# Unread TensorE products in the twist and the refinement, and an earlier copy of the first vectors

**Trace summary.** The page is one execution under the profiler, slowest core; times in us unless marked ns, Lnnn a source line. Parts: engine busy times, 40 slices in busy tenths (PEclk is TensorE's granted clock), DMA queues, the critical chain, the costliest instruction groups (busy, mean ns, idle before and its releaser), DMA issues.

```text
span 464.0 us, 6432 instructions; the slowest of 8 cores (462.2 to 464.0 us)
## 1 busy us (share of the span) xinstructions
PE 242.7 (52%) x948; PEld 189.9 (41%) x948; DVE 423.7 (91%) x3337; ACT 161.7 (35%) x739; POOL 90.0 (19%) x169
## 2 busy tenths in 40 slices
PE   3355555555544344434233333686885850289972
PEld 1233334444433233323222222275774850279751
DVE  5999999999999999999999999998899999975766
ACT  2334343344434433333223232544252320034350
POOL 5222222222222222222322222000000000011302
PEclk9999999999999999999999999977788875559997
DMA  6400000000000000000000000000000000000001
GB/s 183 124 2 0 1 2 1 1 0 1 1 1 1 1 1 1 1 1 1 2 1 1 1 1 1 1 0 1 1 0 2 1 1 1 0 2 0 1 0 46
DMA packets 5150, 4.48 MB, mean 10 GB/s; under 512 B 466, under 2 KB 4084, under 8 KB 5108
## 3 DMA queue, kind: packets, MB, share of 16 engines
q1 hardware_dynamic: 5108, 4.08, 3.1%
HBM read 3.56 MB, written 0.52 MB: 9 GB/s over the span
## 4 chain that ended last, share of the span: by engine, by line
DVE 72%; PE 13%; POOL 6%; issue 4%; ACT 4%; POOLq 0%; DVEq 0%; ACTq 0%
DVE xrow L876 6%; DVE hc L852 6%; DVE junk_v L869 6%; POOL norm L443 5%; DVE hc L867 4%; PE bank L585 4%; DVE BQ L807 4%; DVE BQ L811 4%; ACT junk_a L299 3%; DVE hc L861 3%; DVE zt L835 3%; DVE dxs L842 2%; PE bank L592 2%; DVE upd L873 2%; DVE terms L1056 2%
## 5 line engine op out<-in xcount | busy, mean ns | idle before, releaser
L552 PE MATMUL bank<-BQ,prod 128*128 128x127 f32 (+62 forms) x252 | 86.9, 442 | 154.6 <-DVE zt L835 154.6
L552 PEld LDWEIGHTS bank<-BQ,prod 128*128 128x128 f32 x252 | 63.1, 311 | 182.9 <-DVE zt L835 181.8
L443 POOL TENSOR_TENSOR norm<-sumsq,half_col 128x1 f32<-128x1 f32 x126 | 73.1, 580 | 206.5 <-ACT junk_a L299 112.1
L301 ACT ACTIVATE junk_t<-xrow 128x126 f32<-128x126 f32 (+62 forms) x126 | 31.2, 248 | 79.1 <-DVE xrow L876 79.0
L585 PE MATMUL bank<-hid,WihT 128*128 128x128 f32 (+3 forms) x144 | 44.4, 472 | 9.6 <-DVE hid L952 8.5
L299 ACT ACTIVATE junk_a<-xrow 128x127 f32<-128x127 f32 (+62 forms) x63 | 17.8, 283 | 81.1 <-DVE xrow L876 80.0
L585 PEld LDWEIGHTS bank<-hid,WihT 128*128 128x128 f32 x144 | 32.7, 243 | 18.6 <-DVE hid L952 10.0
L335 ACT ACTIVATE gates<-bank,b_col 128x128 f32<-128x128 f32 (+3 forms) x72 | 27.6, 426 | 28.4 <-PE bank L592 22.2
L811 DVE SCALAR_TENSOR_TENSOR BQ<-xrow,upd,BQ 128x127 f32<-128x127 f32 (+62 forms) x126 | 35.4, 281 | 0.0
L876 DVE SCALAR_TENSOR_TENSOR xrow<-xrow,hc,bank 128x127 f32<-128x127 f32 (+62 forms) x126 | 35.3, 280 | 0.0
L807 DVE SCALAR_TENSOR_TENSOR BQ<-xrow,upd,BQ 128x127 f32<-128x127 f32 (+62 forms) x126 | 35.3, 280 | 0.0
(11 more groups left out here) (393 smaller groups left out, 687.4 us busy)
## 6 DMA issues: line engine op xcount, KB each, us to landing
xs<-in_x SPq DMA_DIRECT2D x2, 256.0 KB, 3.9
out<-wnat SPq DMA_DIRECT2D x4, 128.0 KB, 1.8
W_sb<-in_L_gnn_W SPq DMA_DIRECT2D x1, 192.0 KB, 3.0
Wqkv_sb<-in_L_gnn_Wqkv SPq DMA_DIRECT2D x1, 192.0 KB, 2.8
Wg_sb<-in_L_gnn_Wg SPq DMA_DIRECT2D x2, 64.0 KB
W_sb<-in_L_gnn_W SPq DMA_DIRECT2D x2, 64.0 KB, 2.7
adj_sb<-in_adj SPq DMA_DIRECT2D x1, 64.0 KB, 1.9
Wo_sb<-in_L_gnn_Wo SPq DMA_DIRECT2D x1, 64.0 KB, 2.7
```

The lines of the kernel that those rows point to most:

```text
L301: act.activation(junk_t[:, q + 1:N], xrow[k % 2][:, q + 1:N], ACT.Square, accum_out=tail[:, :])
L443: pool.tensor_tensor(norm2[:, :], sumsq4[:, :], half_col[:, :], ALU.pow).then_inc(norm_done, 1)
L552: pe.matmul(bank_y[k % 2][:, q:N], prod[:, z:z + 1].broadcast_to([N, N]), BQ[:, 0, q:N], start=True, stop=True)\
```

**Old kernel.**

- time, median of 3 runs: 465.82 us (465.71 to 466.83)
- profiled execution: 466.11 us, span of the slowest core 464.0 us
- VectorE (DVE) busy: 423.7 us, 91%
- TensorE (PE) busy: 242.7 us, 52%
- ScalarE (ACT) busy: 161.7 us, 35%
- chain that ended last: DVE 72%, PE 13%, POOL 6%, issue 4%, ACT 4%

**Task.**

```python
x = layernorm(x + L0(x, adj))       # two graph convolutions, then LSTMs over windows of 1 to 4 nodes
x = layernorm(x + L1(x, adj))
x = layernorm(x + L2(x, W, adj, bias))   # split adjacency: diagonal, upper, lower
x = layernorm(x + L3(x, adj, Wqkv, Wo))  # masked attention

def L1(features, A, W1, b1, W2, b2):
    deg = sum(A, 0) + sum(A, 1) - diagonal(A)
    d = where(deg > 0, rsqrt(deg), 0)
    _, U = eigh(d[:, None] * (diag(deg) - A) * d[None, :])
    h = relu(einsum('mn,bnd->bmd', U.T, features) @ W1 + b1)
    return einsum('nm,bmd->bnd', U, h @ W2 + b2)
```

**Patch.** At six points of the twist VectorE now counts up a new semaphore, `twist_reached`: at the upper reciprocal that segments 4, 6 and 7 issue, at the last backward ratios, at the product into AU, and at the one into from_end. TensorE waits for each in turn and issues 16, 12, 8, 10, 14 and 9 unread products, then 5 more behind `z2_done`, all of them ahead of the transpose of zt. In the refinement 2 to 6 unread products are put into each gap, and the 8 in front of the last transpose become 7. On VectorE the copy of the first vectors into U is moved ahead of the arguments of the reciprocals (rec) and of least_torn.

```diff
@@ -172,7 +172,7 @@
         gate_done, gate_read, tanh_done = sem("gate_done"), sem("gate_read"), sem("tanh_done")
         c_mul, c_done, h_done = sem("c_mul"), sem("c_done"), sem("h_done")
 
-        z2_done, root_done = sem("z2_done"), sem("root_done")
+        z2_done, root_done, twist_reached = sem("z2_done"), sem("root_done"), sem("twist_reached")
         twist_chain, sweep_chain, narrow = sem("twist_chain"), sem("sweep_chain"), sem("narrow")
         levels_set, levels_spread = sem("levels_set"), sem("levels_spread")
         width_set, diagonal_set = sem("width_set"), sem("diagonal_set")
@@ -608,14 +608,21 @@
                     pe.matmul(bank[spare][:, 0:N], ident[:, :], ident[:, :], start=True, stop=True)
 
 
+            for reached, times in enumerate((16, 12, 8, 10, 14, 9)):
+                pe.wait_ge(twist_reached, reached + 1)
+                keep_clock(times)
+            pe.wait_ge(z2_done, 1)
+            keep_clock(5)
             pe.wait_ge(vec_ready, 1)
             pe.transpose(bank[3][:, 0:N], zt[:, :], ident[:, :]).then_inc(e_ten, 1)
+            keep_clock(4)
 
             pe.wait_ge(vt_ready, 1)
             pe.matmul(bank[4][:, 0:N], QT[:, :], VT[:, :], start=True, stop=True).then_inc(e_ten, 1)
             pe.wait_ge(lam_in, 1)
             pe.matmul(bank[7][:, 0:N], ones[:, :], deg_row[:, :], start=True, stop=True).then_inc(lam_out, 1)
             pe.matmul(bank[6][:, 0:N], VT[:, :], QT[:, :], start=True, stop=True).then_inc(e_ten, 1)
+            keep_clock(2)
             for r in range(REFINE):
                 last = r == REFINE - 1
                 pe.wait_ge(rf_in, 3 * r + 1)
@@ -624,19 +631,24 @@
                     pe.matmul(bank[1][:, 0:N], U[:, :], BQ[:, 1, :], start=True, stop=True).then_inc(basis_done, 1)
                 else:
                     pe.matmul(bank[3][:, 0:N], U[:, :], U[:, :], start=True, stop=True).then_inc(rf_S, 1)
+                keep_clock(3, 5)
                 pe.wait_ge(rf_in, 3 * r + 2)
                 pe.matmul(bank[5][:, 0:N], U[:, :], AU[:, :], start=True, stop=True).then_inc(rf_C, 1)
                 if last:
                     pe.matmul(bank[3][:, 0:N], U[:, :], U[:, :], start=True, stop=True).then_inc(rf_S, 1)
+                keep_clock(2 if last else 4, 7 if last else 1)
                 pe.wait_ge(rf_gamma, r + 1)
                 if not last:
                     pe.matmul(bank[4][:, 0:N], UT[:, :], gam[:, :], start=True, stop=False)
                 pe.matmul(bank[6][:, 0:N], gam[:, :], UT[:, :], start=True, stop=False)
+                keep_clock(6 if last else 5, 7 if last else 1)
                 pe.wait_ge(rf_in, 3 * r + 3)
                 if not last:
                     pe.matmul(bank[4][:, 0:N], UT[:, :], E[:, :], start=False, stop=True).then_inc(rf_UE, 1)
                 pe.matmul(bank[6][:, 0:N], E[:, :], UT[:, :], start=False, stop=True).then_inc(rf_EU, 1)
-            keep_clock(8, 3)
+                if not last:
+                    keep_clock(2)
+            keep_clock(7, 3)
             pe.wait_ge(vec_signed, 1)
             pe.transpose(bank[4][:, 0:N], UT[:, :], ident[:, :]).then_inc(e_ten, 1)
             keep_clock(3, 3)
@@ -1168,6 +1180,10 @@
                 rp = rpoly1[:, s_, levels[0]:levels[1], :]
                 return link.mark(v.reciprocal(rp, rp))
 
+            def inverted_for_clock(s_, levels):
+                rp = rpoly1[:, s_, levels[0]:levels[1], :]
+                v.reciprocal(rp, rp).then_inc(twist_reached, 1)
+
             def ratios(d, forth, segs):
                 out = (QFB if forth else RFB)[:, d, ::1 if d == 0 else -1].rearrange("p (s t) -> p s t", t=SEG)[:, segs, :]
                 here, following = slice(1, SEG + 1), slice(2, SEG + 2)
@@ -1197,7 +1213,10 @@
                 at_terms = block_terms(0)
                 if s_ > 0:
                     link.need(at_guarded)
-                    inverted(s_ - 1, UPPER)
+                    if s_ in (SEGMENTS - 4, SEGMENTS - 2, SEGMENTS - 1):
+                        inverted_for_clock(s_ - 1, UPPER)
+                    else:
+                        inverted(s_ - 1, UPPER)
                 link.need(at_terms)
                 at_state = block_state(0)
                 if s_ >= SEGMENTS - 2:
@@ -1223,7 +1242,8 @@
             link.need(inverted(SEGMENTS - 1, (1, SEG + 2)))
             ratios(1, True, REST)
             at_forth = ratios(0, True, REST)
-            ratios(1, False, REST)
+            v.tensor_tensor(RFB[:, 1, ::-1].rearrange("p (s t) -> p s t", t=SEG)[:, REST, :], poly1[:, REST, 1:SEG + 1, 1],
+                            rpoly1[:, REST, 2:SEG + 2, 1], ALU.mult).then_inc(twist_reached, 1)
             link.need(at_forth)
             at_less = link.mark(v.tensor_tensor(gam[:, :], QFB[:, 1, :], dxs[:, :], ALU.subtract))
             ratios(0, False, REST)
@@ -1236,7 +1256,8 @@
             link.need(at_sizes)
             at_least = link.mark(v.tensor_reduce(es[:, 8:9], zt[:, :], AX.X, ALU.min))
             link.need(at_clipped)
-            v.scalar_tensor_tensor(AU[:, 1:N], RFB[:, 1, 1:N], -1.0, E_rep[:, 0:N - 1], ALU.mult, ALU.mult)
+            v.scalar_tensor_tensor(AU[:, 1:N], RFB[:, 1, 1:N], -1.0, E_rep[:, 0:N - 1], ALU.mult, ALU.mult)\
+                .then_inc(twist_reached, 1)
             link.need(at_least)
             at_smallest = link.mark(v.scalar_tensor_tensor(zt[:, :], zt[:, :], es[:, 8:9], from_end[:, :], ALU.is_le, ALU.mult))
             v.scalar_tensor_tensor(E[:, 0:N - 1], RFB[:, 0, 0:N - 1], -1.0, E_rep[:, 0:N - 1], ALU.mult, ALU.mult)
@@ -1249,7 +1270,8 @@
             v.tensor_copy(zdn[:, 0:1], onehot[:, 0:1])
             at_ends = link.mark(v.tensor_copy(zup[:, N - 1:N], onehot[:, N - 1:N]))
 
-            v.scalar_tensor_tensor(from_end[:, :], gam[:, :], 1.0, onehot[:, :], ALU.mult, ALU.mult, accum_out=es[:, 12:13])
+            v.scalar_tensor_tensor(from_end[:, :], gam[:, :], 1.0, onehot[:, :], ALU.mult, ALU.mult, accum_out=es[:, 12:13])\
+                .then_inc(twist_reached, 1)
             link.need(at_ends)
             link(v.tensor_tensor(zdn[:, :], zdn[:, :], onehot[:, :], ALU.subtract))
             link(v.tensor_tensor(zt[:, :], zdn[:, :], zup[:, :], ALU.add))
@@ -1308,13 +1330,13 @@
             v.wait_ge(e_ten, 5)
             v.tensor_copy(VT[:, :], bank[3][:, 0:N]).then_inc(vt_ready, 1)
             first_stats(0, range(1, GB))
+            v.wait_ge(e_ten, 6)
+            v.tensor_copy(U[:, :], bank[4][:, 0:N]).then_inc(rf_in, 1)
             link.need(at_lam)
             v.wait_ge(lam_out, 1)
             at_differences = link.mark(v.tensor_scalar(rec[:, :], lam_row, es[:, 16:17], GUARD, ALU.subtract, ALU.add))
             at_least = link.mark(v.tensor_scalar(least_torn, lam_row[:, N - 1:N], 8 * EPS_LAPACK / 2 ** 0.5, es[:, 15:16],
                                                  ALU.mult, ALU.mult))
-            v.wait_ge(e_ten, 6)
-            v.tensor_copy(U[:, :], bank[4][:, 0:N]).then_inc(rf_in, 1)
             norm_aggr(0, 0)
 
             v.wait_ge(rf_in, 1)
```

**Effect.** The kernel now needs 0.85% more time.

The changed kernel takes 470.17 us, the median of 5 runs, against 465.71 us for the kernel before. The first three of these five runs of the kernel before gave the 465.82 us above. The ratio is 1.0085, 95% interval 1.0067 to 1.0103; like every ratio here it comes from the undisturbed runs alone and is not the quotient of the two medians, and it leaves out a run of 476.86 us in which two cores of one die had a lower granted clock. The profiled execution took 470.22 us; its slowest core, core 1, spans 468.2 us.

The account below looks back on a forecast made before the run. TensorE's in-order queue of unread products was to hold the transpose of zt: +6.7 us, less 4.0 us from the refinement's full clock, net +2.7 us, giving 468.5 us, between 464.9 and 470.4; chance 0.74 slower.

Parts of the forecast that it names:

- the unread products put ahead of the transpose of zt do not fit: TensorE's queue before the transpose: 74 products take 16.6 us, only 11.7 us are there; 6.5 to 7 us late.
- The return of the clock: TensorE's unread products ahead of the transpose: the first 4 to 5 us run at half clock, doing half as much.
- The gain in the refinement: Transpose of zt to first aggregation product, 16.8 us before: about 4 us less with the clock up.
- the first corrected U: Refinement up to this point: about 1.0 us less, with clock up and the reciprocals' argument behind the copy.
- the second gamma: Refinement, at this point: 0.5 us less with the clock up.
- The term that came out too large: End of the refinement: 2.1 to 2.5 us less, where unread products held the last transpose after the signed vectors.
- The earlier copy of the first vectors into U: VectorE, refinement: reciprocals' argument behind the copy, counted with the clock in about 1.0 us up to first corrected U.
- The strongest way to the other side: Queue empties earlier, or signing's wait and clock give back over 7 us: about 463 us; chance of faster 0.13.

**Why the prediction was right, and what it sized wrong.**

The prediction was 468.5 us, with a chance of 0.74 for slower; the kernel took 470.17 us, ratio 1.0085. The direction and the cause held, and the size was short by 1.7 us.

**The main cause: the unread products put ahead of the transpose of zt do not fit.** zt holds the vectors that VectorE hands to TensorE, and TensorE takes its work in order. The prediction counted 74 products of 0.225 us against the 11.7 us between the first mark and the vectors, and added 2.2 us for the start at half clock. Measured: the products run without a gap from 389.38 to 408.34 us on the slowest core while the vectors could have been taken at 401.09, so the transpose is 7.25 us later behind its input than before, and VectorE stands idle for 7.09 us. On the other cores it is 6.5 to 6.9 us later. The prediction's own working ends at 409.1 us, 7.1 us after the transpose was possible at 402.0; it said 6.5 to 7 and carried 6.7 into the sum. With 38 products in place of the 74, on one chip, the kernel went from 470.09 to 462.47 us (ratio to the kernel before 1.0092 and 0.9929), and the delay was gone on every core. That is what shows the cause: the surplus alone turns a gain of 0.7% into a loss of 0.9%. Of those 7.6 us the wait is 6.5 to 7.5 us.

**The return of the clock** was put at 4 to 5.4 us of unbroken work after the start. The slowest core was granted 0.50 for about the first 4.9 us and full clock from then on; the seven others had it back after 3.3 to 4.1 us. The Trainium skill, page "TensorE: Matmul & The Clock Gate", section "What's actually happening", says that the gate is set by how busy the engine has been recently. The trace agrees: the clock rose in a stretch without a gap, and, with the refinement's unread products taken out, fell to 0.50 just before 412 us, after TensorE had been busy for 2.40 of 4 us and 1.13 of 2 us.

**The gain in the refinement was counted at 4.0 us and measured 3.48 us** on the slowest core (13.34 us from the transpose of zt to the first aggregation product, 16.82 before), 3.2 to 3.5 on all. The parts up to the signed vectors were right: 1.0 us counted up to the first corrected U and 0.5 us at the second gamma, 0.87 and 0.54 us measured, so the signing starts 11.82 us after the transpose of zt instead of 13.24. The term that came out too large is the last one, the 2.1 to 2.5 us that were to come back because the signed vectors no longer wait for the unread products in front of the last transpose. They still wait a little: from the start of the signing, which itself takes about 0.3 us, to that transpose it was 2.62 us and is 0.73, so 1.89 us came back. A further 0.17 us came from the 3 products behind it, 2.06 us together. The sum of 4.0 us had also taken the upper end of that term.

**A term was missing from the sum: 1.34 us on the slowest core alone**, from the first aggregation product to TensorE's last product (37.98 us, 36.64 before). Its clock was at 0.66 on the mean from 445 to 450 us, while the seven other cores kept full clock and 36.6 us. The time is that of the slowest core: without the dip this one would have ended at 466.9 us and the next, at 467.0, would have set it, so 1.2 us of the dip are paid. When the change ran again, three cores had this dip and they were the slowest three; with 38 products no core had it. The sum of the spans is then 7.25 - 3.48 + 1.34 - 0.94 (VectorE reached zt earlier on this core) + 0.03 = 4.2 us, where the prediction had 6.7 - 4.0 = 2.7.

What decides which cores dip is not settled. In the two profiles of the change the four cores that dipped are those whose clock had come back latest, about 4.9 to 5.4 us after the first unread product against 3.3 to 4.1 us on the other twelve, and by that they had also waited longest for the transpose (7.58 to 7.80 us against 6.81 to 7.19). The long wait is not what makes the dip: with no unread product ahead of the transpose it was 0.42 us, and all six cores at full clock dipped. Nor is a late return enough: with 38 products the clock came back after about 5.2 and 5.3 us on two cores, and neither dipped. How busy TensorE was just before does not tell them apart either: 1.53 of the 3 us from 442 us on the core that dipped, 1.70 on the next slowest, which did not.

**The earlier copy of the first vectors into U** was given no price of its own. Alone, on the kernel before, it moved the signed vectors 0.3 us ahead of where they were, and the time not at all (ratio 0.9997, 0.9987 to 1.0006).

**The strongest way to the other side**, an early end of the queue and about 463 us, did not occur in this kernel. With 38 products in place of the 74, where the queue did end early, 462.47 us were measured.

**What to carry to other kernels.**

Unread work that holds a clock up stands in an in-order queue, and all that is behind it waits: add up its instructions at both clocks, from the first mark to the first product that matters, before looking at what the clock gives. Here 74 products needed 19.0 us of an 11.7 us stretch and 38 fitted; the time from the transpose to the next stage was the same with either, 13.3 or 13.4 us. Marks only say when such products may start and never when they must end, so a surplus at one mark is carried to the next.

**What the runs showed of the hardware beyond this.**

- Taking the 31 unread products out of the refinement, with the 74 ahead of it left in, made the changed kernel slower still, not faster (476.24 us, 1.0183 of the kernel before on that chip, where the change had 1.0085 and 1.0092 on others; the chips differ, so the size is loose). On the core shown, TensorE came from 10 us without a gap and was then busy 2.40 of 4 us and 1.13 of 2 us, with no idle stretch of even 1 us, and the clock fell to 0.50 just before 412 us; it was back by 422, and till then TensorE was busy 1.48 to 2.00 of every 2 us. Products that nobody reads, between products that are read, are worth 2.2 us here, from the transpose of zt to the aggregation (15.6 us against 13.34).
- A third value of the granted clock, 0.81, stood on some cores of one chip. In the profile with 38 unread products ahead of the transpose it appeared on cores 2, 3, 6 and 7 within the same microsecond, from 313 to 314 us, in the LSTM stage; from then on they were at 0.81 wherever they were not at 0.50. They span 464.8 to 466.4 us, and cores 0, 1, 4 and 5, which never had it, 458.4 to 460.1 us. The Trainium skill, page "TensorE: Matmul & The Clock Gate", section "Seeing it yourself", tells of a limit on peak current that takes a whole die to 13/16 of the clock, 0.81, once three of its cores run dense products. The value agrees; that it takes the whole die is not what this execution shows, where two cores of each die had it and two had not.
